# A semaphore per tile for the first gather, an earlier find for the second expert, and a later spread table

### What does this kernel compute?

```python
x = x + tanh(g_xattn[0]) * xattn(ctx, layernorm(x), mask)
xt = layernorm(x).reshape(1792, 256)
S = sigmoid(xt @ Wg).T                      # 8 x 1792
G, I = top_k(S, 448)                        # k = n * 2 / 8
ex = xt[I]                                  # 8 x 448 x 256
hid = gelu(einsum('ekh,ehf->ekf', ex, W1) + b1[:, None, :])
out = (einsum('ekf,efh->ekh', hid, W2) + b2[:, None, :]) * G[..., None]
x = x + tanh(g_ffn[0]) * zeros_like(xt).at[I].add(out)
```

### What does the change do?

The four transfers of the first gather each signal a semaphore of their own, and the first expert's transposes wait tile by tile, with tiles in the outer loop and the two banks in the inner one. The second expert's `find` moves ahead of these transposes, and 14 warm-up products stand before it where 26 stood before the transposes. The table of the experts 2 to 7, `spread(2, E)`, moves from before the first expert's hidden rows to behind its `lows_ex(1)`. The waits on the gather's semaphore are counted anew, since the first gather no longer counts in it.

```diff
+        first_in = [sem(f"first_in{t}") for t in range(ST)]
...
-            def gather(e, par, n):
+            def gather(e, par, n, first=False):
...
-                        bounds_check=TOK - 1).then_inc(ex_in[par], 16)
+                        bounds_check=TOK - 1).then_inc(first_in[t] if first else ex_in[par], 16)
...
-            gather(0, 0, 0)
+            gather(0, 0, 0, first=True)
...
-                wait_for(dve, ex_in[par], 16 * ST * n)
+                if par == 0 and isinstance(n, int) and n == 1:
+                    for t in range(ST):
+                        dve.wait_ge(first_in[t], 16)
+                else:
+                    wait_for(dve, ex_in[par], 16 * ST * (n if par else n - 1))
...
                 if more:
                     lows_ex(e + 1)
+                if first:
+                    spread(2, E)
                 if more > 1:
                     hot(e + 2)
...
             gates(1, 1)
-            spread(2, E)
...
+            def transpose_first():
+
+                for t in range(ST):
+                    wait_for(pe, first_in[t], 16)
+                    for kc in range(KD):
+                        last = nc.tensor.transpose(bankX[kc][:, t * S:(t + 1) * S], ex[:, 0, t, kc * P:(kc + 1) * P],
+                                                   ident[0:S, 0:S])
+                        if t == ST - 1:
+                            last.then_inc(ext_full, 1)
+
             def transpose_ex(e, par, n):
-                wait_for(pe, ex_in[par], 16 * ST * (n + 1))
+
+                wait_for(pe, ex_in[par], 16 * ST * (n + par))
...
             find(0)
-            warm(26)
-            transpose_ex(0, 0, 0)
+            warm(14)
             find(1)
+            transpose_first()
```

### What did one profiled run look like?

The page is one execution under the profiler, slowest core; times in us unless marked ns, Lnnn a source line. Parts: engine busy times, 40 slices in busy tenths (PEclk is TensorE's granted clock), DMA queues, the critical chain, the costliest instruction groups (busy, mean ns, idle before and its releaser), DMA issues.

```text
span 725.7 us, 15902 instructions
## 1 busy us (share of the span) xinstructions
PE 664.2 (92%) x4735; PEld 549.0 (76%) x4735; DVE 569.3 (78%) x1551; ACT 501.2 (69%) x1018; POOL 349.9 (48%) x382
## 2 busy tenths in 40 slices
PE   7899999999999999999999999941299999999993
PEld 7667877877777778778778777730289999999993
DVE  7888888888888888889888877458758887778770
ACT  2679888989989989889889899950015544455530
POOL 1644564654654645546546536131043466555633
PEclk9999999999999999999999999985579999999998
DMA  7310140110101100101100000013012465545522
GB/s 206 110 36 1 29 163 14 37 36 24 34 20 39 34 19 28 46 13 34 46 13 6 19 13 8 14 39 117 0 33 90 100 163 156 153 102 132 124 26 27
DMA packets 29894, 41.80 MB, mean 58 GB/s; under 512 B 3488, under 2 KB 23904, under 8 KB 29856
## 3 DMA queue, kind: packets, MB, share of 16 engines
q1 hardware_dynamic: 24224, 33.99, 15.1%
q0 software_dynamic: 5632, 7.34, 6.1%
HBM read 33.98 MB, written 7.34 MB: 57 GB/s over the span
## 4 chain that ended last, share of the span: by engine, by line
PE 85%; DVE 7%; issue 2%; ACT 1%; DMA 1%; POOL 1%; SPq 0%; POOLq 0%; DVEq 0%; ACTq 0%
PE bankK L410 21%; PE bankV L410 20%; PE bankS L410 11%; PE bankO L1932 7%; PE bankP L1916 7%; PE bankS L1906 7%; PE bankT L1882 4%; DVE hit L1619 2%; PE bankT L1837 2%; PE bankT L1891 1%; DMA lat_w<-in_L_xattn_ln_l_b_dram 1%; PE bankO L2175 1%; PE bankT L2194 1%; DVE cand L1627 1%; PE bankT L1964 1%
## 5 line engine op out<-in xcount | busy, mean ns | idle before, releaser
L525 POOL TENSOR_TENSOR rnorm<-ss_max,minus_half 122x8 f32<-122x8 f32 (+1 forms) x80 | 134.9, 1686 | 6.7
L410 PE MATMUL bankV<-even 128*122 128x512 f32 x384 | 105.3, 409 | 0.0
L410 PE MATMUL bankK<-even 128*122 128x512 f32 x366 | 99.8, 408 | 1.0 <-DVE even L1315 0.5
L1248 DVE CUSTOM_DVE_ANT_0 prob<-bankS,nm 112x488 f32<-112x488 f32 x128 | 82.3, 661 | 18.1 <-PE bankS L1906 15.6
L633 POOL DMA_INDIRECT ex<-tokens_scratch,idx x32 | 48.1, 1504 | 96.3 <-issue 73.0
L523 POOL TENSOR_SCALAR ss_max<-ss 122x8 f32<-122x8 f32 (+1 forms) x80 | 27.9, 349 | 133.2 <-DVE ss L1213 133.1
L772 ACT ACTIVATE prob<-prob,least 112x488 f32<-112x488 f32 x128 | 90.3, 708 | 1.0 <-DVE least L1248 0.8
L779 ACT ACTIVATE prob<-prob,rden 112x488 f32<-112x488 f32 x128 | 84.2, 706 | 0.0
L410 PEld LDWEIGHTS bankK<-even 128*122 128x122 f32 x366 | 63.8, 185 | 22.5 <-issue 6.2
L786 ACT ACTIVATE pT<-bankP 122x448 f32<-122x448 f32 x128 | 69.5, 543 | 15.4 <-PE bankP L1916 13.3
L1213 DVE TENSOR_REDUCE ss<-sq 122x8 f32<-122x512 f32 (+1 forms) x80 | 54.7, 684 | 30.7 <-ACT sq L735 29.6
(11 more groups left out here) (241 smaller groups left out, 1444.4 us busy)
## 6 DMA issues: line engine op xcount, KB each, us to landing
raw<-in_L_ffn_W_dram SPq DMA_DIRECT2D x16, 1024.0 KB, 5.8
ctx_in<-in_ctx_dram SPq DMA_DIRECT2D x16, 375.0 KB
x_in<-in_x_dram SPq DMA_DIRECT2D x16, 112.0 KB
x_res<-in_x_dram SPq DMA_DIRECT2D x16, 112.0 KB, 2.1
out_dram<-x SPq DMA_DIRECT2D x16, 112.0 KB, 1.9
tokens_scratch<-x SPq DMA_DIRECT2D x16, 112.0 KB, 1.9
raw<-in_L_xattn_Wkv_dram SPq DMA_DIRECT2D x2, 512.0 KB, 8.6
mask<-in_mask_BxS_bk_dram SPq DMA_DIRECT2D x1, 656.2 KB, 8.8
```

Source lines behind the costliest of these rows:

```text
L410: mm = nc.tensor.matmul(out, lhs(a), rhs(b), start=first and n == 0, stop=last and n == 2)
L525: nc.gpsimd.tensor_tensor(rnorm[0:rows, m, :], ss_max[0:rows, m, :], minus_half[0:rows, 0:H], ALU.pow).then_inc(rn_done, 1)
L1248: nc.vector.tensor_tensor_reduce(prob[:, h % 4, :], bankS[0:S, h % 2, 0:KP], nm[:, par, :], 1.0, MIN_START, ALU.add, ALU.min, least[:, h:h ...
```

### How fast was the old version?

| what | value |
|---|---|
| median time (3 runs) | 729.86 us (728.62 to 731.31) |
| profiled execution, time / span | 727.47 us / 725.7 us |
| mean granted TensorE clock | 0.955 |
| busy share PE / DVE / ACT / POOL | 92% / 78% / 69% / 48% |
| first expert's index gathers issued | 529.91 to 535.35 us |
| second expert's one-hot rows written | 532.09 to 534.17 us |
| first expert's first product | 539.70 us |

### What was predicted before the run?

It took a cross-engine chain to bound the expert stage's start, then TensorE once the first expert's products run. The terms -0.4 - 0.5 + 1.7 sum to +0.8 us; it predicted 731.3 us, range 728.8 to 734.6.

### What happened to the run time?

Run time went up by 0.59%.

The changed kernel takes 733.75 us (median of 8 runs, 731.64 to 734.5); the kernel before takes 728.86 us in the same comparison (8 runs, 726.09 to 731.31). The ratio is 1.0059 with a 95% interval of 1.0044 to 1.0074, so it is slower by 3.2 to 5.4 us. The profiled execution took 734.2 us with a span of 732.4 us; before it was 727.47 us and 725.7 us.

What follows compares the result with a forecast made beforehand.

Steps and rivals of the forecast that it cites:

- The tile by tile transposes: After the last gather lands: two transposes left instead of four, so ScalarE's copy starts about 0.4 us sooner.
- The table off VectorE's way at the first hidden rows: First hidden rows waited while VectorE built the table; part of this wait reached TensorE, a saving put at 0.5 us.
- The third expert's find behind the table: Table ahead of the third expert's one-hot rows: 2.7 us delay against 0.65 us slack, a stall of about 1.7 us.
- The clock: First expert: fourteen warm-ups may raise the clock too late, costing another 2.5 to 3 us; about four chances in ten.
- the likeliest case: Whole kernel: 731.3 us, with a chance of 0.68 for within 0.5% of the kernel before.
- the second find's move: Second expert's find, already hidden under the wait for the subtractions: moving it removes nothing.

### Why the change was slower, and where the prediction was right or wrong

The change made the kernel slower by a ratio of 1.0059 (1.0044 to 1.0074), from 728.86 to 733.75 us. The main cause is TensorE's clock: the changed order leaves TensorE thinly used between the second expert's find and the first expert's products. The granted clock falls to 0.50 (the 1.2 GHz level) about 1 us ahead of the products, and they run at it for about the first 5.8 of their 12.62 us. From the first product to the second matrix it took 13.16 us; with twelve unused warm-up products put into the gaps, and nothing else altered, it took 10.49 us. That gives back 2.67 us, where the whole stage, from the start of the first find to the second half of the second matrix, had lost 3.69 us in the traces, and the whole kernel went from 733.75 to 730.62 us. The second cause is the displaced table: with it the distance between the two halves of the second matrix is 7.43 us, with the table alone put back 5.75 us, and the kernel went from 733.75 to 730.95 us.

The 3.69 us come out as 2.67 for the clock and 1.69 for the third find, less 0.41 that the table's move gains at the first hidden rows and 0.26 from the tile by tile transposes. With the gaps filled and the table put back, 727.96 us was measured, a ratio to before of 0.9982 (0.996 to 1.0003). That the clock is the larger of the two causes is read from the traces alone: in the repeated runs filling the gaps took the ratio to before from 1.0059 to 1.0024, and putting the table back took it to 1.0029, which is too close to rank them.

**The tile by tile transposes.** The prediction had them save 0.4 us, because only two transposes remain after the last landing, where ScalarE's first copy had waited for four. From the start of the first find to the first product it was 13.20 us before, and 12.83 to 12.94 us in the four kernels that transpose each tile as it lands and whose clock held up to there or fell only in TensorE's last wait. The mechanism held; the saving is 0.3 us.

**The table off VectorE's way at the first hidden rows.** Put at 0.5 us, measured 0.42 us: 10.91 us from first product to second matrix with the table in its old place and the clock at 1.00, 10.49 us with it moved. With the clock low the table's place made no such difference, 13.00 us in the old place against 13.16 us in the new one. So the clock's fall also swallowed this gain.

**The third expert's find behind the table.** Put at +1.7 us, since the one-hot rows had 0.65 us of slack and got 2.7 us of work in front of them. Measured between the two halves of the second matrix: 7.43 - 5.74 = 1.69 us. This was right (VectorE needs 0.55 + 2.16 us for the table), and it is the reason why the change would have lost even with the clock at full rate: 0.99 us and 0.36 us of TensorE's idle time stand directly on the one-hot rows. With the gaps filled, so that the clock did not fall, the stage from the start of the first find to the second half of the second matrix lost 30.86 - 29.84 = 1.02 us, where the prediction had 0.8 us.

**The clock.** Here the likeliest case failed. The prediction gave four chances in ten to a loss of 2.5 to 3 us, ending at about 733.5 to 734 us, and put 731.3 us, within 0.5% of before, as the likeliest time. That forecast was of 1.4 us above the 729.86 us it started from; measured were 4.9 us above 728.86 us. The loss by the clock came in the profiled execution and again with the table put back alone. Its size was right (2.67 us), its mechanism wrong. It is luck that the measured 733.75 us agrees with the 733.5 to 734 us. The prediction feared that fourteen warm-ups would raise the clock too late. They raised it in the microsecond from 534, some 8 us ahead of the products and about 5 us behind the start of the first find, where it took 7.6 us before. It had the warm-ups end near 532.5, some 4.3 us after their start and ahead of the second find. Their 28 records took 4.68 to 5.68 us in the six traces with this order, 5.00 us in the changed kernel's, and there the find followed 0.14 us behind them.

What the change took away was work that stood between the landing of the tiles and the products. Before, the warm-ups ended as the last tile landed and the second find stood between the transposes and the products: TensorE was busy for 0.94, 0.89, 0.30 and 1.00 of the four microseconds from 537. In the changed kernel it was busy for 0.45, 0.22, 0.41 and 0.00 of the four from 538, in the last of which the clock fell. With the same early find and the gaps filled, the clock stayed at 1.00 in both traced kernels, one of which had started its find and raised its clock at nearly the same times as the changed one. The step that failed is the search for a late rise alone, where a fall should have been looked for as well. The prediction also counted the second find's move as removing nothing, because it was hidden. Its time was hidden, but its 0.95 us of work filled the wait. No run moves the find alone, so how much of the fall is due to its move and how much to the twelve fewer warm-ups is not shown.

The Trainium skill, in "TensorE: Matmul & The Clock Gate", section "HAM oscillation — how this bites in real kernels", describes TensorE being throttled again when it waits for transfers between short bursts of products. This trace agrees in kind, with the bursts of transposes at 538.82 and 540.16 us between waits for a gather, and the clock at 0.73 in the microsecond from 541 and 0.50 in the next. TensorE's longest idle time in this stretch was 1.88 us, so here the clock fell without one long wait.

**What stays open.** The order of before is not safe either. With only the table moved and TensorE's order as before, the traced execution had the same fall, 13.27 us from the first product to the second matrix, and the kernel took 731.71 us, a ratio to before of 1.0035 (1.0013 to 1.0057). How often each order falls can't be read from one trace a kernel. If the old order fell as often as the new one, the change should have cost only about the 1.0 us of the trace without a fall; it cost 3.2 to 5.4 us. From this it is likely, though no run counts it, that the new order falls more often. With the table put back alone, so that only TensorE's order and the waits tile by tile differ, the ratio to before was 1.0029 (1.0003 to 1.0054), which points the same way.

**What of the idle time matters.** With the table in its old place and eight warm-up products only behind the transposes, the kernel took 729.15 us, a ratio to before of 0.9999 (0.9985 to 1.0014). The clock fell in its trace, but was back 0.9 us into the products. With twelve only ahead of the transposes it took 730.43 us, a ratio of 1.0028 (1.0012 to 1.0045). There the clock fell 1.2 us into the products and stayed low for 3.4 us. Neither place alone held the clock, and both together did, in one trace each; that the whole stretch counts, and not one wait, is the reading that fits, but the repeated runs don't prove it.

### What carries over to other kernels?

An operation that is hidden under a wait may still be what keeps TensorE's clock up: before moving it, list what TensorE does in each microsecond up to the next long run of products, and look for a fall as well as for a late rise. Where a wait can't be removed, unused products in its gaps can be cheap (here 12 of them gave back about 3 us), but where they stand matters: twelve ahead of the transposes alone gave nothing that could be measured. A table that is taken out of one wait needs a new place whose next consumer has as much slack as the table is long; here there was 0.65 us for 2.7 us.

### What did the runs show of the hardware that was not expected?

The clock's steps do not fall at the same instruction from one execution to the next. Windows of the first 20 us and of the end of the attention stage, where these kernels issue the same work, for before and then for the changed kernel:

```profile
0.00:20.00 20.00, 14.90 (x81) 14.15 (x82) 15.24 (x140) 4.76 (x6) 2.67 (x15) 0.91 0.78 213
460.00:480.00 20.00, 16.45 (x190) 13.33 (x184) 8.27 (x26) 15.78 (x33) 5.94 (x11) 1.00 0.08 22
```

```profile
0.00:20.00 20.00, 13.53 (x78) 12.98 (x79) 14.83 (x136) 4.44 (x5) 2.67 (x15) 0.83 0.78 215
460.00:480.00 20.00, 16.49 (x191) 13.45 (x191) 8.53 (x28) 16.54 (x34) 6.07 (x12) 0.92 0.05 13
```

The mean clock was 0.91 and 1.00 in one, 0.83 and 0.92 in the other, and the first find started at 526.50 and 529.52 us. The kernel with the gaps filled and the table put back had 0.83 and 0.92 as well and started its find at 529.92 us, though it had the lowest median. The changed kernel with warm-ups in the gaps had 0.91 and 1.00 and started it at 526.80 us. Two kernels that lost clock in one place only lie between: 0.84 and 1.00 with 527.64 us, 0.91 and 0.91 with 528.16 us. So the 3 us go with the clock of the execution and not with the code, and a comparison of two spans alone would have charged them to the change. The Trainium skill, in "TensorE: Matmul & The Clock Gate", section "What's actually happening", says that the monitor behind the clock runs freely and does not start with the kernel, so that the point of transition varies; the scatter between these executions agrees.

In the expert stage too, the same 28 warm-up records took 5.00 us with the change, 4.77 us with the table put back and 5.68 us with the warm-ups in the gaps. A fixed number of warm-up products therefore covers a wait of fixed length in some executions only: the 52 records of the old order took 8.87 us and ended at the landing in one, and took 7.91 us and ended 1.04 us ahead of the transposes in another.
